# A graph network on one core: one histogram operand made as signs on ScalarE, and scatters of the last two octets gated tile by tile

## The chip, the cores and the metric

One core of a Trainium2 chip runs the whole kernel. The metric is device time in microseconds of one execution. The engines are PE (TensorE), DVE (VectorE), ACT (ScalarE), POOL (GpSimd, which here issues indirect gathers and scatters and little else) and SP (SyncE, which issues the plain transfers). Each works through its own instruction list in order and waits on semaphores; what stands behind a waiting instruction waits too.

## The reference, cut to what matters

There are 100,000 nodes with 64 features and 25,000 edges, sorted by destination. The first layer needs the out-degree and in-degree of every node as scales:

```python
mask = (src != dst).astype(in_feat.dtype)
out_deg = jax.ops.segment_sum(mask, src, num_segments=N) + 1.0
in_deg = jax.ops.segment_sum(mask, dst, num_segments=N) + 1.0
inv_out = jax.lax.rsqrt(out_deg)[:, None]
...
x = x + _L0_gnn_ref(h, L0_gnn_W1, L0_gnn_b1, L0_gnn_W2, L0_gnn_b2, src, dst)
h = jnp.maximum(_layernorm(x, axis=-1), 0.0)
x = x + _L1_gnn_ref(h, edge_attr_64, edge_attr_128, ..., src, dst)
```

Most nodes have no incoming edge. They go through the dense part of both layers alone; the nodes that are a destination get message sums on top and are written again, over the dense result.

## The kernel before, in words

The edges are cut into 196 tiles of 128, and eight tiles are an octet; with two extra tiles of destinations that lie across row ends there are 198 tiles of destination rows in 25 octets (the last has six). The nodes are 98 blocks of 1024 rows.

**The first part** (lines 284 to 1031) ends in a barrier of all engines. Two things go on in it at once.

The first is the histograms. A node number is split into a low part (which of 256 rows) and a high part (which of 392 columns). For every tile DVE makes four one-hot tiles in f16: two of width 256 in `hot_lo` (L961, L962) and two of width 392 in `hot_hi` (L964 for the destination, L965 for the source). PE multiplies them, four matmuls of 392 columns a tile (L620), which add up in four PSUM banks that are kept for the whole loop: banks 0 and 1 the destination counts, 2 and 3 the masked source counts. `hot_lo` and `hot_hi` have four slots (`GROUP`), so DVE can be at most four tiles ahead of PE: it waits for `s_hist`.

The second is the destination rows of octet `o`. POOL gathers them with one indirect transfer a tile (L522) into a ring of four octets. PE turns them (`step_to`, L590), ACT copies (`step_oxc`, L698), PE centers (`step_co`, L599), ACT squares and takes the positive part (`step_or`, L704 and L705), PE sums and multiplies by the weights (`step_wo`, L609 and L613), ACT and DVE make the scale (`step_or0`, L711 and L713; `step_newton`, L948 to L955), and ACT writes the result (`step_yd`, L719). PE puts the steps of one octet among ten tiles of the histogram (a decade, `DUE = 10`): the turning after tile 10(o+1), the centering two tiles and the multiplication five tiles after that. Nineteen octets lie inside the histogram loop (`OWN_IN_HIST`), six behind it. SP stores the gathered rows of octet `o` and then the results of octet `o-3`, in that order, so a late gather delays the result store behind it; ACT needs the store of octet `o-2` before it writes octet `o`.

Behind the loop DVE waits for `s_hist_end`, copies the counts, ACT makes a first inverse root of the out-degrees from banks 2 and 3 (`step_scale0`, L727 and L731), DVE refines it (L1002 to L1006), sums counts up (L1013) and cuts the scales into bf16 parts (L1020 to L1025), and PE and ACT turn these in 13 groups (L652, L736) among the last octets.

**The second part** starts after the barrier with POOL's gathers (L2385). Dense work on the 98 blocks is spread over its stages B, C and D and a closing stage E. SP stores block `c` of the dense result when `S["o"]` says it is there (`store_out`, L1831), and `confirm` (L1833) waits for that store to land and counts `s_stored` up. `confirm` runs two blocks behind (`CONFIRM = 2`). POOL then scatters the destination rows over the dense result (L2456), one indirect transfer a tile. Each octet first waits until `s_stored` has reached the block of its last destination, which `step_due` (L855 to L859) put into `chunks_due`:

```python
pool.wait_ge(s_stored, pool.value_load(chunks_due[:, o:o + 1], min_val=1, max_val=NBLK))
```

Of the kernel before, what the change touches and what calls it, by code (L numbers as in the profile page):

```python
# [4 lines left out]
ALU = mybir.AluOpType  # L5
# [25 lines left out]
def gnn_kernel(nc, x, src, dst, radial, edge_h, gW1, gb1, gW2, gb2,  # L31
# [66 lines left out]
    with ExitStack() as ctx:  # L98
# [34 lines left out]
        chunks_due = sb("chunks_due", [1, NO], I32)  # L133
# [160 lines left out]
        with ExitStack() as ph:  # L294
# [13 lines left out]
            s_hot, s_hist, s_hist_end = sem("s_hot"), sem("s_hist"), sem("s_hist_end")  # L308
            s_pp, s_pre, s_scale_ln, s_scale0, s_cols, s_tst = (
# [39 lines left out]
            due_f = sb("due_f", [1, NO], I32)  # L349
# [14 lines left out]
            ln_out = sb("ln_out", [P, NC])  # L364
            scale0 = sb("scale0", [P, NC])
# [32 lines left out]
            with nc.Block() as block:  # L398
# [129 lines left out]
                def _(pe):  # L528
# [143 lines left out]
                def _(act):  # L672
# [12 lines left out]
                    act.wait_ge(s_total, 1)  # L685
                    act.activation(root[:], cnt[:, 1], ACT.Ln, bias=1.0).then_inc(s_cl, 1)
                    act.wait_ge(s_cl, 1)
                    act.activation(cnt0[:], root[:], ACT.Exp, scale=-0.5).then_inc(s_c0, 1)
                    act.wait_ge(s_w, 16 * W_LOADS)
                    half_softplus(sb3_col[:], (rest[0:D, 0, 0:1], rest[0:D, 1, 0:1]), 0)  # L690
                    act.wait_ge(s_rest_p, 1)
                    half_softplus(bank[6][:, 0:D], (rest[:, 2, :], rest[:, 3, :]), 3)
# [30 lines left out]
                    def step_scale0():  # L723

                        act.wait_ge(s_hist_end, 1)
                        for h in range(2):
                            last = act.activation(blocks(ln_out[:])[:, :, 4 * h:4 * h + 4],  # L727
                                                  bank[2 + h][:, 0:HC].rearrange("p (b j) -> p b j", j=4), ACT.Ln, bias=1.0)
# [10 lines left out]
                    for o in range(NO):  # L739
                        if o == OWN_IN_HIST:  # L740
                            step_scale0()
                        if o <= OWN_IN_HIST:
                            step_oxc(o)
                            step_or(o)
                        if OWN_IN_HIST <= o < NO - 1:
                            step_oxc(o + 1)
                        step_or0(o)
                        if OWN_IN_HIST <= o < NO - 1:
# [8 lines left out]
                def _(dve):  # L757
# [41 lines left out]
                    link(dve.tensor_copy(hi_f[:], bits_a[:]))  # L799
                    dve.wait_ge(s_const, 1)  # L800
# [52 lines left out]
                    def step_due():  # L853

                        link(dve.tensor_copy(due_f[:, 0:NO - 1],  # L855
# [1631 lines left out]
```

## Time and profile before

| | |
|---|---|
| median of three runs | 1792.34 us (1788.96 to 1795.77) |
| the profiled execution's own time | 1791.1 us |
| its span | 1789.5 us |
| first part, start of the span to the last store of a result | 0 to about 331 us |
| busy over the span | PE 77%, DVE 69%, POOL 70%, ACT 46% |
| mean granted TensorE clock | 0.892 |

A share over the whole span mixes stages with different limits. In the rows below, times are microseconds from the start of the span, and a row of a timeline gives the start, the time taken, the engine, the line and what is done. Instructions of one engine overlap a little, so the time from one start to the next is what an instruction costs its engine, and it is shorter than the duration beside it.

### The profile page before, as it was taken

To read this page: it belongs to the slowest core of one execution; us is meant where nothing else is said; L and a number is where in the kernel's file an instruction comes from. 1 tells how busy PE (TensorE), PEld (TensorE's weight loads), DVE (VectorE), ACT (ScalarE), POOL (GpSimd) and SP (SyncE) were. 2 spreads that over 40 slices of the span, in tenths; PEclk is the share of its full clock that TensorE was granted. 3 is DMA by queue.
4 is the path that set the end of the run, shared out by engine and by line. 5 is a ranking of instruction groups with operands and counts; after the bars stand their busy time and mean duration, and the time that the engine had idled before them with its cause. 6 is when DMAs were issued, how large, how long until landed. Compare 5 with 4: busy or idle time off the path is not lost.

```text
span 1789.5 us, 27428 instructions
## 1 busy us (share of the span) xinstructions
PE 1373.3 (77%) x8615; PEld 1056.0 (59%) x8615; DVE 1242.0 (69%) x2998; ACT 821.1 (46%) x1906; POOL 1251.0 (70%) x1211
## 2 busy tenths in 40 slices
PE   3799885567556688888877678967887887779993
PEld 1466553335434467767666556746777776657772
DVE  6999873138678866666667567856675676688883
ACT  0233324465455444444333233424565565566662
POOL 5888777477777777777077777547777567776733
PEclk9899997678788799999888889979898899899997
DMA  1232233687677467777576557854453544233431
GB/s 47 52 69 56 69 71 71 193 240 218 183 203 213 122 150 178 180 177 167 135 202 175 163 164 195 221 146 112 135 144 101 129 136 116 64 109 130 138 110 47
DMA packets 446072, 247.49 MB, mean 138 GB/s; under 512 B 363261, under 2 KB 391228, under 8 KB 445780
## 3 DMA queue, kind: packets, MB, share of 16 engines
q1 hardware_dynamic: 408168, 214.47, 43.6%
q0 software_dynamic: 37760, 31.26, 7.6%
q8 instruction: 71, 1.16, 0.3%
q14 instruction: 73, 0.60, 0.1%
HBM read 155.46 MB, written 91.69 MB: 138 GB/s over the span
## 4 chain that ended last, share of the span: by engine, by line
PE 37%; POOL 18%; issue 11%; ACT 7%; DVE 7%; DMA 1%; POOLq 0%; ACTq 0%; DVEq 0%; SPq 0%
POOL p_cio L2385 11%; POOL p_xs L2394 6%; PE bank_e L1391 5%; PE bank_fl L1380 4%; PE bank_e L1266 4%; PE bank_e L1243 3%; PE bank_d L1266 3%; PE bank_d L1281 2%; PE bank_d L1292 2%; PE bank_e L1527 2%; PE bank_e L1483 2%; PE bank_d L1254 2%; PE bank_e L1444 1%; PE bank_e L1416 1%; PE bank_e L1429 1%
## 5 line engine op out<-in xcount | busy, mean ns | idle before, releaser
L2394 POOL DMA_INDIRECT p_xs<-table_x,p_code_x x196 | 205.4, 1048 | 109.8 <-issue 57.6
L522 POOL DMA_INDIRECT p_own<-in_x_dram,p_dst_u x198 | 237.1, 1198 | 64.3 <-issue 60.0
L2456 POOL DMA_INDIRECT out_dram<-p_res,out_u x198 | 204.2, 1031 | 110.1 <-issue 62.8
L2394 POOL DMA_INDIRECT p_xs<-table_h,p_code_c x196 | 204.2, 1042 | 99.1 <-issue 59.4
L2385 POOL DMA_INDIRECT p_cio<-table_c,row_u x196 | 197.4, 1007 | 80.6 <-issue 59.4
L2394 POOL DMA_INDIRECT p_xs<-in_x_dram,src_u x196 | 197.7, 1009 | 59.7 <-issue 59.7
L620 PE MATMUL bank<-p_hot_hi,p_hot_lo 128*128 128x392 f16 x784 | 150.7, 341 | 21.0 <-DVE p_hot_hi L965 20.5
L620 PEld LDWEIGHTS bank<-p_hot_hi,p_hot_lo 128*128 128x128 f16 x784 | 76.0, 100 | 89.1 <-DVE p_hot_hi L965 35.0
L1266 PE MATMUL bank_d<-gW,p_h1T 128*128 128x128 f32 x784 | 112.9, 291 | 2.7 <-DVE p_h L2068 2.6
L1266 PEld LDWEIGHTS bank_d<-gW,p_h1T 128*128 128x128 f32 x784 | 106.7, 207 | 4.8 <-issue 4.0
L1292 PE MATMUL bank_d<-p_hsT,gW 128*128 128x512 f32 x196 | 103.9, 612 | 4.0 <-ACT p_hsT L1607 4.0
L1391 PE MATMUL bank_e<-p_y,p_seg 128*128 128x64 f32 (+1 forms) x784 | 101.5, 287 | 0.0
L1391 PEld LDWEIGHTS bank_e<-p_y,p_seg 128*128 128x128 f32 x784 | 100.8, 208 | 0.0
L1607 ACT ACTIVATE p_res<-bank_e 128x512 f32<-128x512 f32 (+1 forms) x75 | 44.2, 589 | 107.6 <-PE bank_e L1335 99.2
L2034 DVE TENSOR_REDUCE p_var<-p_sq 128x8 f32<-128x512 f32 x98 | 67.0, 683 | 36.5 <-ACT p_sq L1625 35.6
L2068 DVE SCALAR_TENSOR_TENSOR p_h<-bank_d,p_rel 128x512 f32<-128x512 f32 x98 | 67.3, 687 | 33.9 <-PE bank_d L1307 31.4
L1640 ACT ACTIVATE p_rel<-bank_d 128x512 f32<-128x512 f32 x98 | 58.2, 594 | 53.4 <-PE bank_d L1295 53.4
L1380 PE MATMUL bank_fl<-p_seg,p_y 128*128 128x100 f32 x392 | 77.4, 352 | 0.0
L1243 PE MATMUL bank_e<-ident,p_hs 128*128 128x128 f32 x392 | 66.6, 297 | 13.4 <-DVE p_hs L2047 8.2
L1307 PE MATMUL bank_d<-bias,ones 65*128 65x512 bf16 x98 | 39.8, 406 | 47.2 <-ACT p_rel L1645 47.2
L1625 ACT ACTIVATE p_sq<-p_xT 128x512 f32<-128x512 f32 x53 | 33.2, 627 | 80.0 <-DVE p_xT L2058 79.9
L1483 PE MATMUL bank_e<-p_xs,p_seg 128*128 128x128 f32 (+1 forms) x392 | 59.0, 316 | 12.1 <-DMA p_xs<-table_h,p_code_c 12.1
(379 smaller groups left out, 3680.6 us busy)
## 6 DMA issues: line engine op xcount, KB each, us to landing
p_seg<-seg_d SPq DMA_DIRECT2D x72, 512.0 KB, 5.3
p_xin<-in_x_dram SPq DMA_DIRECT2D x97, 256.0 KB, 3.1
out_dram<-p_ot SPq DMA_DIRECT2D x97, 256.0 KB
p_res<-in_edge_attr_dram SPq DMA_DIRECT2D x24, 512.0 KB
p_res<-dst_rows SPq DMA_DIRECT2D x24, 512.0 KB, 6.4
seg_d<-p_seg SPq DMA_DIRECT2D x24, 512.0 KB, 7.0
table_h<-p_res SPq DMA_DIRECT2D x48, 256.0 KB, 3.8
table_x<-p_res SPq DMA_DIRECT2D x48, 256.0 KB, 3.9
```

What stands on the lines that cost most here:

```text
L522: pool.indirect_dma_start(own[:, o % VO, t * D:(t + 1) * D], None, x, bass.IndirectOffsetOnAxis(ap=dst_u[:, n:n + 1], axis=0), bounds_chec ...
L620: last = pe.matmul(bank[b][:, 0:HC], hot_lo[:, n % GROUP, b // 2, (b % 2) * P:(b % 2 + 1) * P], hot_hi[:, n % GROUP, b // 2, :], start=Fal ...
L1243: last = pe.transpose(e0[:, q * P:(q + 1) * P], rows[:, q * P:(q + 1) * P], ident[:])
L1266: pe.matmul(to[:, q * P:(q + 1) * P], rows[:, q * P:(q + 1) * P], w[:], start=(q == 0), stop=False, skip_group_check=True)
L1292: pe.matmul(d2[:], gW1_2[:], hsT[:], start=True, stop=False, skip_group_check=True)
L1380: last = pe.matmul(fl[:, at:at + 4 * (REPEAT // 2)].rearrange("p (r t k) -> p r t k", t=2, k=2), rows(q), seg[:, g % VS, 2 * q:2 * q + 2, ...
L1391: last = pe.matmul(e3[:, t * D:to], seg[:, g % VS, t, :], y[:, o % 2, t // 2, at:at + to - t * D], start=(t == 0), stop=False, skip_group_ ...
L1483: last = pe.matmul(e3[:, t * D:to], seg[:, (2 * NO + o) % VS, t, :], xs[:, g % VG, t * D:to], start=True, stop=True)
L2068: dve.scalar_tensor_tensor(h2[:], d3[:], SLOPE, rel2[:], ALU.mult, ALU.add).then_inc(S["h2"], 1)
L2385: pool.indirect_dma_start(cio[:, n, :], None, table_c, bass.IndirectOffsetOnAxis(ap=row_u[:, n:n + 1], axis=0), bounds_check=last_c, oob_i ...
L2394: pool.indirect_dma_start(xs[:, g % VG, t * D:(t + 1) * D], None, table, bass.IndirectOffsetOnAxis(ap=rows[:, n:n + 1], axis=0), bounds_ch ...
L2456: pool.indirect_dma_start(out, bass.IndirectOffsetOnAxis(ap=out_u[:, n:n + 1], axis=0), res[:, n, :], None, bounds_check=last_node, oob_is ...
```

## The change

In the first part, the fourth one-hot tile (source, high part) is no longer made by DVE. ACT makes a tile of signs in its place, from `iota_hi` and a bias `half_up = 0.5 - hi`: +1 where the column is at or above the source's high part, -1 below. The matmul is the same. Bank 2 and 3 now hold sums of signs, and behind the loop DVE halves them and takes differences of neighbouring columns, which gives the counts (`deg`). ACT's list is written anew: one sign for every tile, and the octet steps put among them by tile number. PE waits for both `s_hot` and `s_signs`.

In the second part, `chunks_due` has an entry for every tile. Octets 0 to 22 wait once, as before, for their last tile's block; the 8 and 6 tiles of octets 23 and 24 wait each for its own. `CONFIRM` is 1 and the confirming of a block stands ahead of the next block's store.

```diff
-                        dve.tensor_scalar(hot_hi[:, t, 0, :], iota_hi[:], hi_f[:, 1, n:n + 1], None, ALU.is_equal)
-                        dve.tensor_scalar(hot_hi[:, t, 1, :], iota_hi[:], hi_f[:, 0, n:n + 1], None,
+                        dve.tensor_scalar(hot_hi[:, t, 0, :], iota_hi[:], hi_f[:, 1, n:n + 1], None,
                                           ALU.is_equal).then_inc(s_hot, 1)
...
+                    dve.tensor_scalar(half_up[:], hi_f[:, 0], -1.0, 0.5, ALU.mult, ALU.add).then_inc(s_half_up, 1)
...
                     for n in range(T):
                         pe.wait_ge(s_hot, n + 1)
+                        pe.wait_ge(s_signs, n + 1)
...
+                    def step_signs(n):
+                        act.wait_ge(s_hist, n + 1)
+                        act.activation(hot_hi[:, n % GROUP, 1, :], iota_hi[:], ACT.Sign,
+                                       bias=half_up[:, n:n + 1]).then_inc(s_signs, 1)
...
-                    for o in range(NO):
+                    for n in range(T):
+                        step_signs(n)
+                        if n == 8:
+                            step_rest()
+                        if n % DUE == 2 and n >= DUE:
+                            step_oxc(n // DUE - 1)
+                        if n % DUE == 4 and n >= DUE:
+                            step_or(n // DUE - 1)
+                        if n % DUE == 7 and n >= DUE:
+                            step_or0(n // DUE - 1)
+                        if n % DUE == 1 and n >= 2 * DUE:
+                            step_yd(n // DUE - 2)
...
                     dve.wait_ge(s_hist_end, 1)
+                    for h in range(2):
+                        last = dve.tensor_scalar(upto_hi[:, h], bank[2 + h][:, 0:HC], 0.5, None, ALU.mult)
+                    link(last)
+                    dve.tensor_tensor(deg[:, :, 1:HC], upto_hi[:, :, 1:HC], upto_hi[:, :, 0:HC - 1], ALU.subtract)
+                    dve.tensor_tensor(deg[:, :, 0:1], upto_hi[:, :, 0:1], upto_hi[:, :, HC - 1:HC], ALU.add).then_inc(s_deg, 1)
...
-        CONFIRM = 2
+        CONFIRM = 1
...
+                                if 0 <= c - 5 - CONFIRM < NBLK:
+                                    confirm(c - 5 - CONFIRM)
                                 if 0 <= c - 5 < NBLK:
                                     store_out(c - 5)
                                 if c + LEAD < NBLK:
                                     fetch_x(c + LEAD)
-                                if 0 <= c - 5 - CONFIRM < NBLK:
-                                    confirm(c - 5 - CONFIRM)
...
                     for c in range(TICKS - 5, NBLK):
+                        confirm(c - CONFIRM)
                         store_out(c)
...
                         pool.wait_ge(S["res"], o + 1)
-                        pool.wait_ge(s_stored, pool.value_load(chunks_due[:, o:o + 1], min_val=1, max_val=NBLK))
-                        pool.sem_inc(s_turn, 1)
                         for t in range(nt2(o)):
                             n = o * J + t
+                            if o >= NO - 2 or t == 0:
+                                due = n if o >= NO - 2 else n + J - 1
+                                pool.wait_ge(s_stored, pool.value_load(chunks_due[:, due:due + 1], min_val=1, max_val=NBLK))
+                                pool.sem_inc(s_turn, 1)
```

## Rows read from the trace of the kernel before

**Rows 1.** Busy time by stage: start:end, length, engines, clock, DMA share, GB/s.

```profile
123.00:184.00 61.00, 60.65 (x384) 39.77 (x382) 60.59 (x267) 23.42 (x78) 49.72 (x38) 1.00 0.27 63
```

**Rows 2.** POOL's gathers grouped, windows 60 to 190, 190 to 262, 262 to 314.

```profile
L522 POOL DMA_INDIRECT p_own<-in_x_dram,p_dst_u x82 | 108.2, 1319 | 25.0 <-issue 25.0
...
L522 POOL DMA_INDIRECT p_own<-in_x_dram,p_dst_u x50 | 58.5, 1170 | 15.2 <-issue 15.2
...
L522 POOL DMA_INDIRECT p_own<-in_x_dram,p_dst_u x39 | 40.7, 1045 | 11.9 <-issue 11.9
```

**Rows 3.** Waits: total us, times, longest; windows 264:331, 20:335, 186:264.

```profile
PE bank L590 <- DMA p_own<-in_x_dram,p_dst_u: 14.3, 3, 7.5
...
SPq L438 <- DMA p_own<-in_x_dram,p_dst_u: 235.3, 24, 13.4
...
PE bank L599 <- ACT p_oxT L698: 9.8, 6, 2.7
```

**Rows 4.** Timeline of DVE: first operation of tiles 12 and 20; one tile later.

```profile
60.32 0.29 DVE L961 TENSOR_SCALAR p_hot_lo<-iota_lo,p_lo_f 128x256 f16<-128x256 f16 x1
...
69.33 0.28 DVE L961 TENSOR_SCALAR p_hot_lo<-iota_lo,p_lo_f 128x256 f16<-128x256 f16 x1
...
126.79 0.27 DVE L961 TENSOR_SCALAR p_hot_lo<-iota_lo,p_lo_f 128x256 f16<-128x256 f16 x1
...
127.47 0.31 DVE L965 TENSOR_SCALAR p_hot_hi<-iota_hi,p_hi_f 128x392 f16<-128x392 f16 x1
127.70 0.30 DVE L961 TENSOR_SCALAR p_hot_lo<-iota_lo,p_lo_f 128x256 f16<-128x256 f16 x1
```

**Rows 5.** Timeline of POOL: two gathers inside the histogram loop.

```profile
128.28 1.53 POOL L522 DMA_INDIRECT p_own<-in_x_dram,p_dst_u  x1 [0.30 <-issue]
130.11 1.52 POOL L522 DMA_INDIRECT p_own<-in_x_dram,p_dst_u  x1 [0.30 <-issue]
```

**Rows 6.** Timeline of PE: one decade, from one octet's turning to the next.

```profile
124.84 0.60 PE L590 MATMUL bank<-ident,p_own 128*128 128x128 f32 x4
...
127.54 2.15 PE L620 MATMUL bank<-p_hot_hi,p_hot_lo 128*128 128x392 f16 x12
129.53 1.03 PE L609 MATMUL bank<-halves,p_osqT 128*128 128x100 f32 x8
...
131.31 3.48 PE L620 MATMUL bank<-p_hot_hi,p_hot_lo 128*128 128x392 f16 x20
134.63 0.60 PE L590 MATMUL bank<-ident,p_own 128*128 128x128 f32 x4
```

**Rows 7.** Timeline of ACT: squares, then two 392-wide operations back to back.

```profile
127.74 0.60 ACT L704 ACTIVATE p_osqT<-bank 128x512 f32<-128x512 f32 x1 [1.66 <-PE bank L599]
...
269.70 0.93 ACT L727 ACTIVATE p_ln_out<-bank 128x392 f32<-128x392 f32 x2
```

**Rows 8.** Timeline behind the loop: counts read, scales cut, octet 22 copied, last ACT operation.

```profile
264.60 1.36 DVE L994 COPY p_both<-bank 128x392 f32<-128x392 f32 x2 [5.91 <-PE bank L640]
...
284.87 0.97 DVE L1025 TENSOR_TENSOR p_io_cut<-p_io_rest,p_io_cut 128x784 bf16<-128x784 f32 x1
...
298.49 0.60 ACT L698 ACTIVATE p_oxT<-bank 128x512 f32<-128x512 f32 x1 [4.82 <-PE bank L590]
...
330.49 0.31 ACT L736 ACTIVATE ioT<-bank 128x128 bf16<-128x128 f32 x1
```

**Rows 9.** ScalarE's table load, grouped by line over the span.

```profile
L673 ACT ACT_TABLE_LOAD x1 | 1.3, 1283 | 7.3 <-PEq L284 7.3
```

**Rows 10.** The end: last block made, scatters of octets 23 and 24, last store.

```profile
1764.52 0.98 POOL L2456 DMA_INDIRECT out_dram<-p_res,out_u  x1 [22.73 <-SPq L1835]
...
1766.12 0.69 DVE L2074 TENSOR_TENSOR p_ot<-p_h,p_xin 128x512 f32<-128x512 f32 x1
...
1781.25 0.98 POOL L2456 DMA_INDIRECT out_dram<-p_res,out_u  x1 [0.30 <-issue]
...
1766.84 2.02 DMA out_dram<-p_ot
```

More of the change, by code:

```diff
@@ L364, in gnn_kernel @@
             ln_out = sb("ln_out", [P, NC])
+            half_up = sb("half_up", [P, T])
+            upto_hi = sb("upto_hi", [P, 2, HC])
+            deg = sb("deg", [P, 2, HC])
             scale0 = sb("scale0", [P, NC])
@@ L684, in _, with step_rest @@
                     act.wait_ge(s_const, 4)
[L685 to L692, printed above, removed]
+                    act.wait_ge(s_half_up, 1)
+                    def step_signs(n):
+                        act.wait_ge(s_hist, n + 1)
+                        act.activation(hot_hi[:, n % GROUP, 1, :], iota_hi[:], ACT.Sign,
+                                       bias=half_up[:, n:n + 1]).then_inc(s_signs, 1)
+                    def step_rest():
+                        act.wait_ge(s_total, 1)
+                        act.activation(root[:], cnt[:, 1], ACT.Ln, bias=1.0).then_inc(s_cl, 1)
+                        act.wait_ge(s_cl, 1)
+                        act.activation(cnt0[:], root[:], ACT.Exp, scale=-0.5).then_inc(s_c0, 1)
+                        act.wait_ge(s_w, 16 * W_LOADS)
+                        half_softplus(sb3_col[:], (rest[0:D, 0, 0:1], rest[0:D, 1, 0:1]), 0)
+                        act.wait_ge(s_rest_p, 1)
+                        half_softplus(bank[6][:, 0:D], (rest[:, 2, :], rest[:, 3, :]), 3)
                     def step_oxc(o):
@@ L723, in step_scale0 @@
                     def step_scale0():
-                        act.wait_ge(s_hist_end, 1)
+                        act.wait_ge(s_deg, 1)
                         for h in range(2):
                             last = act.activation(blocks(ln_out[:])[:, :, 4 * h:4 * h + 4],
-                                                  bank[2 + h][:, 0:HC].rearrange("p (b j) -> p b j", j=4), ACT.Ln, bias=1.0)
+                                                  deg[:, h].rearrange("p (b j) -> p b j", j=4), ACT.Ln, bias=1.0)
                         last.then_inc(s_scale_ln, 1)
@@ L737, in step_ioc @@
                                        bank[k % 2][:, 0:n * P], ACT.Copy).then_inc(s_ioc, 1)
-                    for o in range(NO):
+                    for n in range(T):
[10 more added lines that the diff above has]
+                            step_yd(n // DUE - 2)
+                    step_or0(OWN_IN_HIST - 1)
+                    step_yd(OWN_IN_HIST - 1)
+                    for o in range(OWN_IN_HIST, NO):
                         if o == OWN_IN_HIST:
                             step_scale0()
-                        if o <= OWN_IN_HIST:
                             step_oxc(o)
                             step_or(o)
-                        if OWN_IN_HIST <= o < NO - 1:
+                        if o < NO - 1:
                             step_oxc(o + 1)
                         step_or0(o)
-                        if OWN_IN_HIST <= o < NO - 1:
+                        if o < NO - 1:
                             step_or(o + 1)
@@ L853, in step_due @@
                     def step_due():
[L855 to L859 removed]
+                        link(dve.tensor_copy(due_f[:], dst_last[0:1, 1:T]))
+                        link(dve.tensor_scalar(due_f[:], due_f[:], 10, None, ALU.logical_shift_right))
+                        dve.memset(chunks_due[:, T - 1:T2], NBLK)
+                        dve.tensor_scalar(chunks_due[:, 0:T - 1], due_f[:], 1, NBLK, ALU.add, ALU.min)
                     def step_total():
@@ L2008, in _ @@
                     for c in range(TICKS - 5, NBLK):
+                        confirm(c - CONFIRM)
                         store_out(c)
-                    for c in range(TICKS - 5 - CONFIRM, NBLK):
+                    for c in range(NBLK - CONFIRM, NBLK):
                         confirm(c)
```

11 lines of the change are left out of this document (4 added, 7 removed).

## The prediction

> **What bounds the kernel now.** I read the busy time by stage first, then the waits, then timelines of each engine inside the first part, and last the end of the trace. Changes of less than about 0.5% (9 us) can hardly be told from none by a measurement of this kernel.
>
> Inside the histogram loop PE and DVE both look full: 60.65 and 60.59 of 61.00 us, ACT only 23.42 [rows 1]. Busy shares do not say who sets the pace, so take one decade. From one turning to the next PE needs 134.63 - 124.84 = 9.79 us with no gap. Twelve hist matmuls take 129.53 - 127.54 = 1.99 and twenty take 3.32, so a tile is 0.67 us and ten are 6.7; the octet's own steps are the other 3.1 [rows 6]. DVE starts a tile every 0.91 us [rows 4], ten are 9.1, and with three small operations of the scale it comes to about 9.7. So PE is at its floor there, at full clock, and DVE only just keeps up. Taking work from DVE gives nothing in such a decade by itself.
>
> What does the first part wait for at its end? Behind the loop PE waits three times for gathered rows, 14.3 us, and SP's stores of these rows wait 235.3 us for POOL all along [rows 3]. POOL never waits for anybody; its idle time is only the 0.30 us between two gathers. So POOL's chain of 198 gathers is the bound of the first part: octet 22, which ACT copies at 298.49 [rows 8], came late from POOL. Even inside the loop POOL's lateness reaches PE: after 186 us PE waits 9.8 us for ACT [rows 3], and ACT was waiting for result stores that stand in SP's queue behind gathered rows.
>
> And POOL is not at its floor. A gather takes 1045 ns after 262 us, where the loop is over, but 1319 ns from 60 to 190 us and 1170 from 190 to 262 [rows 2]. In the loop two gathers start 1.83 us apart [rows 5], which is twice DVE's tile of 0.91, in place of 1.30. A gather falls in with DVE's tiles: it seems to get through once a tile, and otherwise is held up for some 0.5 us. The Trainium skill ("SBUF — State Buffer", SBUF: two separate sides) gives the reason as a lock: a VectorE operation in a two-port mode shuts GpSimd out and it cannot write descriptors. The trace agrees, with 1.53 against 1.00 us.
>
> **The change in the first part.** Four things add up.
>
> POOL. What can be won at most are the excesses over 1045 ns: 82 x 0.274 + 50 x 0.125 = 28.7 us [rows 2]. What stays: DVE's tile loses its last operation, 127.70 - 127.47 = 0.23 us [rows 4], and is 0.68. Two of these are 1.37 us, against a free gather's 1.30 to 1.35. So a gather locked to DVE's tiles would lose 0.07 and not 0.5. Moreover DVE, now faster than PE, really waits about 2.4 us in each decade. With 0.04 to 0.07 lost on some 135 gathers (5 to 9 us), and about 1 us won before 60 us, POOL ends 20 to 25 us sooner. Bounds: 0 if the excess is not DVE's doing, 29 if all of it goes.
>
> The pace of the loop. ACT pays for a sign as for its nearest row, a 392-wide operation: two take 0.93 us, so 0.38 to 0.47 each, with about 0.5 until the result is there [rows 7]. In a decade these are 4.1 us on top of ACT's 3.9 (23.42 over 6.2 decades) [rows 1], so ACT is 8 of 9.8 us busy: not the bound by its sum. But its list is in order, and PE now waits for it every tile. The tight place is the centering. It ends on PE at 127.54 and ACT's squares start 0.20 later [rows 6, 7]. Squares and positive part hold ACT for about 1.0, then comes the sign of tile n+5, ready 0.5 later: 1.7 to 1.8 after the centering. PE has two tiles, 1.34 us, in hand. So it stands 0.4 to 0.5 us a decade. At the turning, at the scale (Ln and Exp) and at the eight result copies PE has enough tiles in hand by the same count. A decade is then 10.2 to 10.3 us, not 9.79: signs cost 17 decades x 0.45 = 8 us where PE was at its floor.
>
> What the loop gets back. Tile 12 starts on DVE at 60.32 and tile 20 at 69.33 [rows 4]. Until then DVE set the pace: 17 tiles x 0.23 = 3.9 us less (the first three are covered by a wait for a transfer), plus 0.7 for `half_up` and the wider `step_due`, and about 1.4 given back because PE becomes the bound from tile 12. Tile 20 starts at 67.5. Side work of DVE of about 5 us (rows, masks) later in the loop is now covered by the four slots and DVE's slack, and PE's 9.8 us of waits for ACT after 186 us [rows 3] go, since POOL is ahead. So tile 190 comes at 67.5 + 17 x 10.3 = 243, and with the last tiles and a us for what is not covered the loop ends at 253 in place of 264.6 [rows 8].
>
> Behind the loop. Halving two banks is like the copies of 1.36 us for two [rows 8], the difference of 782 columns like the 0.97 to 1.2 of the bf16 cut [rows 8], and a small one: 2.9 us more, all on the chain that ends with the cut scales at 285.84. That chain comes 11.6 - 2.9 = 8.7 us sooner, at 277.1. DVE then makes the scale of octet 20 and ACT writes it (2.2 us), and only then copies octet 22: 279.3 in place of 298.49, 19 us sooner. POOL would allow 20 to 25. So both limits nearly meet, and the first part ends 19 us sooner: from there to ACT's last operation, 32 us, nothing differs.
>
> By the Trainium skill ("ScalarE: Activation LUTs", Rules for kernel authors) an ACTIVATE is about 0.3 us plus 0.83 ns an element, an estimate of 0.63 us for a sign, and it advises VectorE for cheap functions. Rows 7 have less, 0.47 at most. By that rule ACT alone would need over 10 us a decade and the first part would win about 4 us, not 19; it is the third case below.
>
> **The change in the second part.** Scatters of octets 23 and 24 run back to back from 1764.52 to 1781.25, 13 steps of 1.287, and the boundary of the octets, with its load and wait, adds nothing, so twelve more such waits cost nothing either [rows 10]. The first had waited 22.73 us: octet 23 needs 95 blocks confirmed (worked out from the input's destinations), and block 94 was confirmed only after the store of block 96. By the same input the tiles from 184 on need 88, 89 and so on to 97 blocks, one a tile, and the last four (194 to 197) all 98. So ten scatters go out as their blocks land and four remain. The last block is made at 1766.12, its store is issued at 1766.84 and lands 2.02 us later [rows 10]; POOL starts about 0.7 after that, at 1769.6, and the fourth scatter at 1773.4 in place of 1781.25. That is 7.8 us less, and what follows the last scatter stays. Confirming one block earlier puts a wait for landing ahead of a store in SP's queue; landing is 2.0 us and even in the drained end the blocks are over 3 us apart, so it is hidden. If a landing took longer than a block's distance, fetches and stores of SP would stand behind it; nothing in the traffic speaks for that.
>
> **Sum.** 1791.1 - 19 - 7.8 = 1764.3 for the profiled execution, whose own time is 1.2 below the median: 1765.5.
>
> **The rivals.**
> - *As forecast* (0.62): first part 12 to 25 us less, time 1760 to 1773.
> - *Free POOL, no stall for signs* (0.12): if a decade stays near 9.79 and gathers fall to 1.35, the first part wins up to 28: 1756.
> - *Signs dearer* (0.12): each 0.1 us more in a decade costs 1.7 us. At 10.8 to 11.2 us a decade the first part wins 4 to 11 and the time is 1773 to 1781. For it: PE waits for ACT tile by tile. Against it: 2 us of room in ACT's sum.
> - *POOL unchanged* (0.09): gathers stay at 1.3 in the loop, because three of four operations still lock it out or the cause is another. Then POOL's end is what it was, the first part wins 0 to 1, and only the end's 7.8 count: 1784.
> - *Slower* (0.04): signs need another table than Ln and Exp. The trace has one load, 1283 ns, in the whole span [rows 9], so all present functions share a table; whether Sign is in it no row shows. If not, two loads a decade, 2.6 us, stand between wo and the next sign, a decade is 12.8 and the loop ends over 40 us later than I have it: about 1808. From a decade of 11.9 us on the kernel is slower than before.
>
> The Trainium skill ("ScalarE: Activation LUTs", Table sets: the hidden batching unit) names relu, copy, identity and abs as in every set and not sign, so it does not exclude this case.
>
> **How the numbers follow.** The likeliest case gives 1765.5, rounded to 1766. The range leaves out the slower case and part of the unchanged POOL: 1755 to 1782. Faster by over 0.5% (under 1783.4): the first three cases and a part of the fourth, 0.89. Same 0.07. Slower 0.04.
>
> **What would show it.** L522's mean from 60 to 240 us near 1.06 to 1.1 us, and its last gather near 290 in place of 313; DVE's tile of three operations with waits on PE each decade; a PE wait of about 0.4 us for L-sign before tile n+5 of each decade, and a period of 10.2 to 10.3; the sign rows at about 0.5 us and no second table load; the loop's end near 253; the barrier near 315 in place of 334; the last four scatters alone behind the last block. Wrong would be: gathers still at 1.3, or a decade over 10.6, which takes the gain away at 1.7 us for each 0.1; or the end of the first part held by the chain of cut scales although POOL is early.

## The result and the profile after

The changed kernel takes 1775.26 us (median of four runs, 1773.06 to 1776.01) against 1793.64 us (median of four, 1788.96 to 1795.77). The ratio is 0.9899, with a 95% interval of 0.9876 to 0.9922. The forecast was 1766 with a range of 1755 to 1782: the time is in the range, but of 26.8 us forecast 18.4 came. The profiled execution took 1773.06 us, its span is 1771.4 us, 18.1 less than before.

A sum of three places gives these 18.1 us. The first part ends at 323.07 (DVE's memset of `p_zrow`, behind the barrier) instead of 334.44: 11.4 us won. From there to the last block of the dense result it is 1432.7 us instead of 1431.7: 1.0 lost, which can't be told from none: over all the runs below this stretch took 1426 to 1442 us, and two executions of one kernel (e6_ring8 and its repetition) had 1439.4 and 1429.2. From the last block to the last scatter it is 7.48 us instead of 15.13: 7.65 won.

The timeline of DVE after, at the three places of the first part that matter (start, time taken, engine, line; in brackets the wait):

```profile
264.68 1.04 DVE L1019 TENSOR_SCALAR p_upto_hi<-bank 128x392 f32<-128x392 f32 x2 [6.21 <-PE bank L645]
...
286.59 0.97 DVE L1056 TENSOR_TENSOR p_io_cut<-p_io_rest,p_io_cut 128x784 bf16<-128x784 f32 x1
...
323.07 0.11 DVE L2057 MEMSET p_zrow<- 128x64 f32 x1
```

The first row is the loop's end: DVE starts on the counts at 264.68, where before it was 264.60 [rows 8]. Nothing of the 11.6 us forecast for the loop came. The second is the end of the chain of cut scales, 287.56 against 285.84 [rows 8].

POOL's gathers after, grouped over 60 to 190 us and over 190 to 262 us, and the last of them:

```profile
L526 POOL DMA_INDIRECT p_own<-in_x_dram,p_dst_u x98 | 100.8, 1029 | 29.9 <-issue 29.9
...
L526 POOL DMA_INDIRECT p_own<-in_x_dram,p_dst_u x54 | 54.9, 1016 | 18.1 <-issue 14.9 <-PE bank L594 3.1
...
290.40 1.59 POOL L526 DMA_INDIRECT p_own<-in_x_dram,p_dst_u  x1 [0.30 <-issue]
```

1319 and 1170 ns [rows 2] became 1029 and 1016. POOL is now so early that it waits for a free slot of its ring (bank L594), which it never did between 60 and 314 us before.

PE's timeline after, over the same decade as [rows 6]:

```profile
124.96 0.60 PE L594 MATMUL bank<-ident,p_own 128*128 128x128 f32 x4
125.39 0.83 PE L625 MATMUL bank<-p_hot_hi,p_hot_lo 128*128 128x392 f16 x4
126.65 0.82 PE L625 MATMUL bank<-p_hot_hi,p_hot_lo 128*128 128x392 f16 x4 [0.42 <-ACT p_hot_hi L694]
127.31 1.02 PE L603 MATMUL bank<-p_oxT,center 128*128 128x512 f32 x2
128.16 1.49 PE L625 MATMUL bank<-p_hot_hi,p_hot_lo 128*128 128x392 f16 x8
130.10 0.82 PE L625 MATMUL bank<-p_hot_hi,p_hot_lo 128*128 128x392 f16 x4 [0.45 <-ACT p_hot_hi L694]
...
132.55 3.52 PE L625 MATMUL bank<-p_hot_hi,p_hot_lo 128*128 128x392 f16 x20
135.90 0.60 PE L594 MATMUL bank<-ident,p_own 128*128 128x128 f32 x4
```

The decade is 135.90 - 124.96 = 10.94 us, 1.15 more than the 9.79 of before, and two waits for a sign account for it (1.21 us by the count that follows). A wait costs more than its bracket. Tiles start 0.66 us apart when nothing is late; here two starts are 126.65 - 125.39 = 1.26 apart, 0.60 lost for a bracket of 0.42. The rest is overlap: a tile takes 0.82 to 0.83 us, and its last 0.17 overlaps the next tile only when that one is ready. The second loses 130.10 - 128.16 - 1.33 = 0.61.

ACT's timeline in that decade shows why the signs are late:

```profile
124.27 1.73 ACT L733 ACTIVATE p_yd<-bank,p_olr 128x64 f32<-128x64 f32 x8
125.84 0.66 ACT L694 ACTIVATE p_hot_hi<-iota_hi,p_half_up 128x392 f16<-128x392 f16 x1
126.35 0.64 ACT L712 ACTIVATE p_oxT<-bank 128x512 f32<-128x512 f32 x1
126.83 1.17 ACT L694 ACTIVATE p_hot_hi<-iota_hi,p_half_up 128x392 f16<-128x392 f16 x2
128.37 0.60 ACT L718 ACTIVATE p_osqT<-bank 128x512 f32<-128x512 f32 x1 [0.36 <-PE bank L603]
128.86 0.59 ACT L719 ACTIVATE p_oreT<-bank 128x512 f32<-128x512 f32 x1
129.34 1.64 ACT L694 ACTIVATE p_hot_hi<-iota_hi,p_half_up 128x392 f16<-128x392 f16 x3
```

The eight result copies hold ACT from 124.27 on; the sign behind them is done at 126.50, and PE goes on at 126.65. The squares wait for the centering of 127.31; the sign behind them starts at 129.34 and ends about 0.62 later, and PE goes on at 130.10. (Whether a slot of the ring, and not ACT's order, holds a sign back is settled by e11_ring_only below.)

ACT's groups after, by line over the span (busy us and mean ns of one, then idle time before them and what ended it), with its one table load:

```profile
L694 ACT ACTIVATE p_hot_hi<-iota_hi,p_half_up 128x392 f16<-128x392 f16 x196 | 110.2, 625 | 20.0 <-DVE p_half_up L827 12.6 <-PE bank L625 7.3
...
L678 ACT ACT_TABLE_LOAD x1 | 1.3, 1283 | 7.3 <-PEq L284 7.3
```

A sign takes 625 ns, and three of them 1.64, so they start 0.51 apart. It is still the one table load of [rows 9].

Behind the loop, ACT's copies of the turned rows of octets 20 to 22 (PE's line 594) after:

```profile
276.89 0.60 ACT L712 ACTIVATE p_oxT<-bank 128x512 f32<-128x512 f32 x1
...
285.13 0.67 ACT L712 ACTIVATE p_oxT<-bank 128x512 f32<-128x512 f32 x1
...
292.56 0.67 ACT L712 ACTIVATE p_oxT<-bank 128x512 f32<-128x512 f32 x1
```

None of them waits any more, nor do those of octets 23 and 24. Octet 22, which waited 4.82 us and was copied at 298.49 [rows 8], is copied at 292.56, 5.9 us sooner; the rest of the 11.4 us comes after it. The waits behind the loop, 262 to 323 us, say what holds the octets now (us in total, times, longest):

```profile
PE bank L613 <- ACT p_yd L733: 4.9, 2, 2.5
```

It is ACT's list, whose result copies stand between PE's steps. (PE's largest wait there, 8.4 us for ACT's copies of the turned scales, was 9.0 before.) The next row gives 280 to 320 us by engine, with the granted clock third from the right:

```profile
280.00:320.00 40.00, 23.41 (x154) 18.39 (x153) 10.78 (x30) 25.80 (x85) 9.85 (x8) 0.88 0.31 81
```

The clock was 0.88 of full here; before, the same window had 0.75. What that is worth can be read from the distance between the turnings of octets 23 and 24, where no octet waits for POOL any more: 308.61 - 301.33 = 7.28 us after, at a granted clock of 1.00; 8.42 before at 0.86; and, in runs described below, 8.51 at 0.85 (e6_ring8), 8.91 at 0.81 (e11_ring_only) and 9.88 at 0.67 (e6b_ring8_again). DVE's first scale operation of octet 22 comes 7.5 us sooner than before (304.30 against 311.76), that of octet 24 11.2 us sooner (317.49 against 328.70). So up to 3.7 of the 11.4 us are gained after POOL's lateness has ended in both kernels, where the octets only follow each other at different clocks. Whether the changed program brings the higher clock about, or this execution merely had it, stays open.

The end after, DVE and POOL, against [rows 10]:

```profile
1755.72 0.69 DVE L2106 TENSOR_TENSOR p_ot<-p_h,p_xin 128x512 f32<-128x512 f32 x1
...
1755.78 1.49 POOL L2490 DMA_INDIRECT out_dram<-p_res,out_u  x1 [1.87 <-SPq L1866]
...
1759.34 0.98 POOL L2490 DMA_INDIRECT out_dram<-p_res,out_u  x1 [2.07 <-SPq L1866]
...
1763.20 0.98 POOL L2490 DMA_INDIRECT out_dram<-p_res,out_u  x1 [0.31 <-issue]
```

The scatters go out as the blocks land, and four stand behind the last block, as forecast.

### The profile page after: what moved, and what is told of

It is laid out like the page before. It is cut to its first block, busy times and chain, and to the rows that moved or that the text cites. A ratio compares the mean times of both kernels' runs of the same rounds, so it can differ in the third digit from the quotient of the medians.

```text
span 1771.4 us, 27677 instructions
## 1 busy us (share of the span) xinstructions
PE 1358.2 (77%) x8615; PEld 1041.8 (59%) x8615; DVE 1204.1 (68%) x2807; ACT 918.2 (52%) x2102; POOL 1226.6 (69%) x1211
## 4 chain that ended last, share of the span: by engine, by line
PE 38%; POOL 15%; issue 10%; DVE 9%; ACT 7%; DMA 1%; POOLq 0%; DVEq 0%; ACTq 0%; SPq 0%
POOL p_cio L2417 10%; POOL p_xs L2426 5%; PE bank_e L1422 5%; PE bank_fl L1411 4%; PE bank_e L1297 4%; PE bank_e L1274 3%; PE bank_d L1297 3%; PE bank_d L1312 2%; PE bank_d L1323 2%; PE bank_e L1558 2%; PE bank_e L1514 2%; PE bank_d L1285 2%; PE bank_e L1475 2%; PE bank_e L1447 1%; PE bank_e L1460 1%
## 5 line engine op out<-in xcount | busy, mean ns | idle before, releaser
L526 POOL DMA_INDIRECT p_own<-in_x_dram,p_dst_u x198 | 210.0, 1060 | 69.4 <-issue 58.2
L2426 POOL DMA_INDIRECT p_xs<-in_x_dram,src_u x196 | 197.9, 1010 | 59.8 <-issue 59.8
L694 ACT ACTIVATE p_hot_hi<-iota_hi,p_half_up 128x392 f16<-128x392 f16 x196 | 110.2, 625 | 20.0 <-DVE p_half_up L827 12.6
L2100 DVE SCALAR_TENSOR_TENSOR p_h<-bank_d,p_rel 128x512 f32<-128x512 f32 x98 | 67.3, 687 | 33.2 <-PE bank_d L1338 30.7
L988 DVE TENSOR_SCALAR p_hot_lo<-iota_lo,p_lo_f 128x256 f16<-128x256 f16 x196 | 59.9, 306 | 24.2 <-PE bank L625 23.9
```

The costliest lines, as they stand in the source:

```text
L526: pool.indirect_dma_start(own[:, o % VO, t * D:(t + 1) * D], None, x, bass.IndirectOffsetOnAxis(ap=dst_u[:, n:n + 1], axis=0), bounds_chec ...
L694: act.activation(hot_hi[:, n % GROUP, 1, :], iota_hi[:], ACT.Sign, bias=half_up[:, n:n + 1]).then_inc(s_signs, 1)
L2100: dve.scalar_tensor_tensor(h2[:], d3[:], SLOPE, rel2[:], ALU.mult, ALU.add).then_inc(S["h2"], 1)
L2426: pool.indirect_dma_start(xs[:, g % VG, t * D:(t + 1) * D], None, table, bass.IndirectOffsetOnAxis(ap=rows[:, n:n + 1], axis=0), bounds_ch ...
```

## The experiments

The marks of all profiled executions, us. The loop's end is PE's last zero product, the barrier is the `p_zrow` row, the tail is from the start of the last block's last operation to that of the last scatter. Ratios are to the kernel before, run on the same chip.

| kernel | mean gather 60–190, ns | loop end | barrier | between | tail | ratio (95%) |
|---|---|---|---|---|---|---|
| before | 1319 | 264.57 | 334.44 | 69.9 | 15.13 | 1 |
| after | 1029 | 264.65 | 323.07 | 58.4 | 7.48 | 0.9899 (0.9876–0.9922) |
| e1_tail | 1310 | 263.76 | 331.67 | 67.9 | 7.44 | 0.9939 (0.9916–0.9962) |
| e2_signs | 1032 | 264.88 | 324.70 | 59.8 | 15.14 | 0.9932 (0.9908–0.9957) |
| e3b_extra_f16 | 1295 | 268.99 | 336.27 | 67.3 | 7.48 | 0.9974 (0.9955–0.9992) |
| e4_extra_reduce | 1076 | 267.99 | 330.76 | 62.8 | 7.48 | 0.9931 (0.9904–0.9958) |
| e5_half_sign | 1073 | 251.80 | 310.23 | 58.4 | 7.64 | 0.9838 (0.9807–0.9870) |
| e11_ring_only | 1065 | 265.51 | 326.59 | 61.1 | 7.48 | 0.9932 (0.9907–0.9956) |
| e6_ring8 | 1074 | 251.05 | 312.14 | 61.1 | 7.46 | 0.9825 (0.9799–0.9850) |
| e6b_ring8_again | 1072 | 251.63 | 317.16 | 65.5 | 7.47 | 0.9836 (0.9804–0.9869) |
| e9_later2 | 1075 | 251.89 | 310.49 | 58.6 | 7.47 | 0.9807 (0.9780–0.9834) |
| e10_newton | 1044 | 251.21 | 309.98 | 58.8 | 7.46 | 0.9822 (0.9794–0.9849) |

**The two halves alone.** e1_tail is the kernel before with the edits of the second part, e2_signs has the edits of the first part and the old tail:

```diff
 e1_tail, on the kernel before:
-        CONFIRM = 2
+        CONFIRM = 1
+                            if o >= NO - 2 or t == 0:
+                                due = n if o >= NO - 2 else n + J - 1
+                                pool.wait_ge(s_stored, pool.value_load(chunks_due[:, due:due + 1], ...
```

> The second part's edits alone (a wait for every tile of the last two octets, confirming one block later instead of two), histograms as before. Theory: the end alone is worth 7.7 us, so the ratio to before is near 0.9957, the time from the last block made to the last scatter falls from 15.13 to about 7.5 us, and the first part is unchanged (barrier near 334). Rival, that the gain comes from the first part alone or that confirming earlier delays SP's queue: ratio 1.000 or more, with SP waiting for landings.

> The signs on ScalarE alone, second part as before. Theory: the first part ends 11.4 us sooner as in the changed kernel (323.0 in place of 334.4), ratio near 0.9937, and the two parts add up to the 18 us of the whole change. Rival, that the two depend on each other (the second part's pace changes with the end's edits): the sum of both alone differs from 18 us by more than 2 us.

The medians were 1782.62 us for e1_tail and 1781.38 for e2_signs, against 1796.6. Their product, 0.9939 x 0.9932 = 0.987, is the whole's 0.9899 within the intervals. The tail gives its 7.7 us by itself (15.13 to 7.44) and leaves the gathers as they were; its barrier is 2.8 us sooner, which no edit of it touches, at a granted clock of 0.70. The signs alone give the fast gathers and 9.7 us at the barrier. SP does wait for landings now, in e1_tail's waits of SP:

```profile
SPq L438 <- DMA p_own<-in_x_dram,p_dst_u: 227.6, 24, 13.6
...
SPq L1834 <- DMA out_dram<-p_ot: 61.2, 46, 2.5
```

These are 46 waits of 2.5 us at most. The second part is no longer for it: barrier to last block took 1428.8 us here and 1431.7 before.

**Is it DVE's f16 operation that slows a gather, or a busy DVE?** Both kernels give DVE a fourth operation a tile again, beside the signs: e3b_extra_f16 the old one (392 columns, f16) into a spare ring that nobody reads, e4_extra_reduce a reduction of 168 f32 values.

```diff
 e3b_extra_f16:
+                        dve.tensor_scalar(extra[:, t, :], iota_hi[:], hi_f[:, 0, n:n + 1], None,
+                                          ALU.is_equal).then_inc(s_hot, 1)
 e4_extra_reduce:
+                        dve.tensor_reduce(extra[:, n:n + 1], src_f[:, 0:168], AX_X, ALU.max).then_inc(s_hot, 1)
```

> The changed kernel, and VectorE makes the fourth one-hot tile (392 wide, f16) all the same, into a ring of scratch tiles nobody reads. Theory, that VectorE's f16 operations keep GpSimd from issuing: gathers in the histogram loop go back from 1.03 to 1.2 us or more, where the run with a float32 reduction of the same cost had 1.076 and 1.027, the last gather comes at 300 or later in place of 290, and the first part ends at 328 to 334. Rival, that gathers got faster because the loop is slower paced or because work moved to ScalarE: gathers stay below 1.08 us.

> The changed kernel, and VectorE has a fourth operation a tile of about the same cost to it (about 0.23 us), but a float32 reduction of 168 columns to one. Theory, that the kind of the operation matters (only the f16 elementwise ones shut GpSimd out): gathers stay near 1.03 to 1.08 us and the time near 1775. Rival, that it is VectorE's lack of idle time as such: gathers at 1.2 to 1.3 us as with the f16 operation, and the time of that run.

POOL's gathers in e3b_extra_f16, 60 to 190 us and 190 to 262 us:

```profile
L527 POOL DMA_INDIRECT p_own<-in_x_dram,p_dst_u x83 | 107.5, 1295 | 25.8 <-issue 25.0 <-PE bank L595 0.8
...
L527 POOL DMA_INDIRECT p_own<-in_x_dram,p_dst_u x46 | 58.8, 1278 | 14.0 <-issue 14.0
```

The same in e4_extra_reduce, and under it its engines from 184 to 262 us:

```profile
L527 POOL DMA_INDIRECT p_own<-in_x_dram,p_dst_u x96 | 103.3, 1076 | 30.9 <-issue 27.5 <-PE bank L595 3.4
...
184.00:262.00 78.00, 71.54 (x441) 45.09 (x440) 71.11 (x310) 62.87 (x166) 58.66 (x58) 1.00 0.33 73
```

DVE is busy 69.94 and 71.11 of 78 us in the two, and only the f16 operation slows the gathers, by 0.22 us each. So it is the kind of operation, not DVE's load. With slow gathers the stretch from loop to barrier is 67 to 70 us (before, e1_tail, e3b_extra_f16), with fast ones 58 to 63, in one run 65.5: that is where POOL's gain arrives. Pairs with nearly the same granted clock from 280 to 320 us show it free of the clock: 69.9 before against 62.8 in e4_extra_reduce, both at 0.75, and 67.3 in e3b_extra_f16 at 0.80 against 61.1 in e11_ring_only at 0.79. So fast gathers alone are worth 6 to 7 us there. The loops of both e3b and e4 end 3 to 4 us later than after, which no further run took apart; DVE is again nearly as full as before. That is why e4_extra_reduce took 1782.31 us and not the 1775 expected, with its gathers fast.

Both speeds stand close together in POOL's timeline of e3b_extra_f16:

```profile
129.93 1.00 POOL L527 DMA_INDIRECT p_own<-in_x_dram,p_dst_u  x1 [0.30 <-issue]
...
132.58 1.56 POOL L527 DMA_INDIRECT p_own<-in_x_dram,p_dst_u  x1 [0.30 <-issue]
134.45 1.53 POOL L527 DMA_INDIRECT p_own<-in_x_dram,p_dst_u  x1 [0.30 <-issue]
```

DVE runs its four operations a tile through all of this without a pause, a tile about 0.92 us after the last. Slow gathers start 1.87 us apart, close to two tiles; free ones among them keep their 1.30. DVE's rows under the gather of 134.45:

```profile
134.33 0.31 DVE L992 TENSOR_SCALAR p_hot_hi<-iota_hi,p_hi_f 128x392 f16<-128x392 f16 x1
134.56 0.32 DVE L994 TENSOR_SCALAR p_extra<-iota_hi,p_hi_f 128x392 f16<-128x392 f16 x1
134.79 0.28 DVE L989 TENSOR_SCALAR p_hot_lo<-iota_lo,p_lo_f 128x256 f16<-128x256 f16 x1
134.99 0.34 DVE L990 TENSOR_SCALAR p_hot_lo<-iota_lo,p_lo_f,keep 128x256 f16<-128x256 f16 x1
```

The gather starts 0.12 us after line 992. All 28 gathers of 1.45 to 1.57 us between 60 and 190 us stand like it: each starts 0.08 to 0.13 after that line, and the 28 such gathers of the kernel before start 0.07 to 0.13 after its line 964. So where in DVE's tile a gather starts decides whether it is slowed. The same place costs less where the operations behind it differ: 1.28 to 1.29 us where line 989 doesn't follow 994 at once; 1.06 to 1.14 in the changed kernel, which has no fourth operation (0.07 to 0.13 after line 991); and 1.09 to 1.11 in e4_extra_reduce, where line 994 is the reduction (0.08 to 0.10 after line 992), as here:

```profile
133.46 1.10 POOL L527 DMA_INDIRECT p_own<-in_x_dram,p_dst_u  x1 [0.30 <-issue]
```

Of the others, that of 129.93 starts 0.21 after line 992 and took 1.00, while those that start 0.33 to 0.42 after it took 1.24 to 1.31. Which step inside a gather is held, and by which of the operations behind line 992, stays open.

The f16 type isn't the mark, either. The last gather of the changed kernel, at 290.40, took 1.59 us, and this f32 product of two SBUF operands ran under it:

```profile
289.88 1.22 DVE L1059 TENSOR_TENSOR out_scale<-p_both 128x784 f32<-128x784 f32 x1
```

It ends at 291.10, 0.89 before the gather. Another, at 282.33, took 2.56 us under three casts from f32 to bf16 that ended at 284.02, 0.87 before it.

**What a sign costs the loop.** e5_half_sign makes only the first 196 of the 392 columns of the signs; the other half stays 1.0, so the out-degrees are left out of the computation in part.

```diff
-                        act.activation(hot_hi[:, n % GROUP, 1, :], iota_hi[:], ACT.Sign,
+                        act.activation(hot_hi[:, n % GROUP, 1, 0:HC // 2], iota_hi[:, 0:HC // 2], ACT.Sign,
...
+                    dve.memset(hot_hi[:], 1.0)
```

> The changed kernel with signs made for the first 196 of 392 columns only (the other half of each sign tile keeps a constant, so the out-degrees are left wrong). Theory, that the size of a sign on ScalarE (0.51 us apart, 0.62 until it is there) makes PE wait twice in a decade: at half the width a sign costs some 0.35 apart, both waits go, the decade is 9.8 to 10.0 in place of 10.94, the loop ends near 248 in place of 264.6 and the first part near 310, set by GpSimd's last gather near 285 or by what follows the loop. Rival, that the decade is stretched by something else (a wait for VectorE, the changed order of ScalarE's list): it stays above 10.5 us.

ACT's group, and PE's timeline over a decade, in e5_half_sign:

```profile
L694 ACT ACTIVATE p_hot_hi<-iota_hi,p_half_up 128x196 f16<-128x196 f16 x196 | 77.3, 453 | 22.3 <-DVE p_half_up L828 12.7 <-PE bank L625 9.6
```

```profile
122.26 0.60 PE L594 MATMUL bank<-ident,p_own 128*128 128x128 f32 x4
122.69 1.49 PE L625 MATMUL bank<-p_hot_hi,p_hot_lo 128*128 128x392 f16 x8
...
124.88 1.49 PE L625 MATMUL bank<-p_hot_hi,p_hot_lo 128*128 128x392 f16 x8
126.65 0.82 PE L625 MATMUL bank<-p_hot_hi,p_hot_lo 128*128 128x392 f16 x4 [0.28 <-DVE p_hot_hi L992]
...
132.41 0.60 PE L594 MATMUL bank<-ident,p_own 128*128 128x128 f32 x4
```

A sign 172 ns shorter removes the first wait, and the second, expected to go too, still loses 126.65 - 124.88 - 1.33 = 0.44 us in place of 0.61: 10.15 us a decade, and the loop ends 12.9 us sooner. (The bracket of the second names DVE, whose tile ended at 126.52. That one fills a slot that PE had just freed, so it is ahead of the tile that PE waited for; the sign behind ACT's squares ended at about 126.50, and the same wait in the loop's last decade, at 248.52, is put down to ACT.)

**Ring and order.** e6_ring8 gives the one-hot ring eight slots and puts all of ACT's octet steps three signs later in its list; e9_later2 puts them two later; e11_ring_only has the ring and the old list.

```diff
-        GROUP = 4
+        GROUP = 8
+                    LATER = 3
-                    for n in range(T):
-                        step_signs(n)
-                        if n == 8:
+                    for i in range(T + LATER):
+                        if i < T:
+                            step_signs(i)
+                        if i == 8:
                             step_rest()
+                        n = i - LATER
                         if n % DUE == 2 and n >= DUE:
```

> The changed kernel with eight slots for the one-hot tiles in place of four and ScalarE's octet steps placed three signs later, so that PE has more tiles in hand while ScalarE works on an octet. ScalarE needs about 9.4 us a decade by its sum. Theory: the decade falls from 10.94 to 9.8 to 10.0, the loop ends 16 to 19 us sooner, and the first part 8 to 14 us sooner, until GpSimd's gathers bind again; time about 1765, ratio to before near 0.984. Rival: ScalarE is the bound by its sum and its waits (10.9), or GpSimd binds at once; the first part ends within 2 us of the changed kernel's.

> The same with the octet steps two signs later in place of three. Theory: with three, the copy before the centering comes 0.2 to 0.4 us too late for PE in each decade (10.17 for a floor of 9.79). With two that wait goes: decade 9.8, loop end near 244, and the first part 3 to 6 us sooner unless GpSimd's gathers (the last at 285) bind. Rival: the sign of a tile behind the result copies becomes late instead and the decade stays at 10.1 or more.

> The changed kernel with the ring of one-hot tiles eight deep instead of four, ACT's list left as it is. The run with both (ring of eight and the octet's steps three signs later) had a decade of 10.17 us in place of 10.94. Theory A, the order of ACT's list is what holds PE: ACT's squares stand ahead of the sign of tile n+5 and wait for the centering on PE, so a deeper ring, which only lets ACT and DVE run ahead where ACT is not already held by PE, changes nothing there: a decade of 10.8 to 10.94, loop end 262 to 265, time like the changed kernel's, ratio 0.988 to 0.992. Theory B, the ring's depth alone was the limit (four slots full while ACT could have been further ahead): a decade of about 10.2, loop end 250 to 252, ratio 0.981 to 0.984.

PE's timeline over a decade in e6_ring8:

```profile
121.33 0.60 PE L594 MATMUL bank<-ident,p_own 128*128 128x128 f32 x4
...
123.45 1.12 PE L603 MATMUL bank<-p_oxT,center 128*128 128x512 f32 x2 [0.19 <-ACT p_oxT L714]
...
131.50 0.60 PE L594 MATMUL bank<-ident,p_own 128*128 128x128 f32 x4
```

And in e11_ring_only:

```profile
120.02 0.82 PE L625 MATMUL bank<-p_hot_hi,p_hot_lo 128*128 128x392 f16 x4 [0.45 <-ACT p_hot_hi L694]
...
127.51 0.82 PE L625 MATMUL bank<-p_hot_hi,p_hot_lo 128*128 128x392 f16 x4 [0.42 <-ACT p_hot_hi L694]
...
130.96 0.82 PE L625 MATMUL bank<-p_hot_hi,p_hot_lo 128*128 128x392 f16 x4 [0.45 <-ACT p_hot_hi L694]
```

With order and ring the decade is 10.17 us, where 9.8 to 10.0 was expected, and the kernel 1763.73 us; with the ring alone it is 130.96 - 120.02 = 10.94 us, the same two waits to a hundredth. So the order of ACT's list is what holds PE: the deeper ring only makes room to change the order. (The new order with the ring of four wasn't run.) The signs of e6_ring8 take 623 ns, so both roads work, a shorter sign or an earlier one. e9_later2 was to take away the last 0.19 us wait and didn't, 122.16 to 132.33 is again 10.17: that theory fell. A reading that fits, though no run tested it: ACT's time between PE's scale product and its centering is about 5.3 us by its own rows, PE's 5.1, and shifting all steps together leaves that distance as it is. Its ratio, 0.9807 at 1761.7 us, is the lowest of all, though not told apart from e6_ring8's.

**Again, and what is left behind the loop.** e6b_ring8_again is e6_ring8 once more. e10_newton is e9_later2 with DVE's scale of octet 18 ahead of the degree work instead of behind it:

```diff
+                    for o in range((T - DUE - 9) // DUE + 1, OWN_IN_HIST):
+                        step_newton(o)
                     dve.wait_ge(s_hist_end, 1)
```

> The kernel with eight slots and ScalarE's octet steps three signs later, once more, beside its two descendants on one chip. Theory: ratio to before 0.982 to 0.985 as the first time, a decade of 10.17 us, loop end near 250.

> The run with two signs later, and VectorE makes the scale of octet 18 before it turns to the degrees behind the loop, where ScalarE waited 5.3 us for it. Theory: what follows the loop starts 3 to 4 us sooner and the first part ends 2 to 4 us sooner than with two signs later alone, if gathers allow. Rival: GpSimd's last gather (285) binds and nothing is won.

The repetition gave 1764.65 us, ratio 0.9836, so the gain stands; but its profiled barrier is 5 us later than e6_ring8's with the loop's end the same, at a granted clock of 0.67 from 280 to 320 us where e6_ring8 had 0.73. A difference of 5 us behind the loop in a single profile is thus no evidence on a program. In e10_newton ACT's wait of 5.3 us for DVE's scale is gone (0.64 left), but the barrier moved 0.5 us where 2 to 4 were expected, and the ratio, 0.9822, is not told from e9_later2's. The wait may have been off the chain; since the granted clock from 280 to 320 us was 0.71 here and 0.80 in e9_later2, a gain of a few us could also be hidden, and which it was is not shown.

**The tail in two.** Both are the kernel before plus one edit, one run each. e7_confirm confirms one block behind, ahead of the next store, and keeps the wait per octet:

```diff
-        CONFIRM = 2
+        CONFIRM = 1
...
+                            if t == 0:
+                                due = min(n + J - 1, T2 - 1)
```

e8_tiles waits tile by tile in the last two octets and still confirms two blocks behind:

```diff
+                            if o >= NO - 2 or t == 0:
+                                due = n if o >= NO - 2 else n + J - 1
```

> Before, with only the confirming of stores moved one block ahead; the last octets still wait once each. Theory: octet 23 starts when block 94 has landed, about 5 us sooner relative to the last block made, octet 24 when the last block has landed; the last scatter is 11 to 12 us after the last block is made (15.13 before, 7.5 with both). Rival, that earlier confirming is the whole gain: 7.5 us.

> Before, with only the waits tile by tile in the last two octets; stores are confirmed two blocks behind as before. Theory: blocks 94 to 97 are confirmed within some 3 us of each other at the end, so the last scatters run back to back from a little before the last block has landed: last scatter about 8.5 us after the last block is made (15.13 before, 7.5 with both, 10.3 with the confirming alone).

The tail was 1781.60 - 1771.34 = 10.26 us with the confirmation alone and 1784.59 - 1776.23 = 8.36 with the tile waits alone, against 15.13 with neither and 7.44 with both. Tile waits do most of it; with them the earlier confirmation adds 0.9 us. The confirmation alone was expected to leave 11 to 12 us and the tile waits alone about 8.5.

## Why the prediction came out as it did

**POOL: right.** The gathers should fall to 1.06 to 1.1 us and the last come near 290; they fell to 1.03 and it came at 290.40. That DVE's operation was the cause was argued then and is shown by e3b_extra_f16 against e4_extra_reduce. The "0.04 to 0.07 lost" was near (1029 ns against 1000 undisturbed), though the place in DVE's tile at which a gather starts, which sets the loss, was not part of it. The Trainium skill ("SBUF — State Buffer", SBUF: two separate sides) has this lock; these runs agree, with 1295 ns against 1076.

**The term that was mis-sized: the price of a sign and the stall it makes.** "ACT pays for a sign as for its nearest row, a 392-wide operation: two take 0.93 us, so 0.38 to 0.47 each, with about 0.5 until the result is there." It is 0.51 and 0.62. The row taken was one that reads PSUM and writes f32 behind the loop; it was the nearest in width only, and its pair hid that the second operation starts before the first has ended. From it followed the other miss, that at the turning and the eight result copies "PE has enough tiles in hand": there PE stands once too, by 0.60 us, and by 0.61 where 0.4 to 0.5 was forecast. The mechanism, ACT's list in order, was right, and e11_ring_only and e6_ring8 show it; the size was 1.15 us a decade and not 0.45. 17 decades x 0.7 = 12 us is the whole difference between a loop end of 253 and 264.65; up to tile 20 the sum was right, DVE started it at 68.14 where 67.5 was forecast. (ACT's own 3.9 us a decade in that sum is 23.42 / 6.2 = 3.8; nothing hangs on it.) That the loop ended where it did before is chance: what it won elsewhere and what the signs cost came out equal.

The Trainium skill ("ScalarE: Activation LUTs", Rules for kernel authors) had 0.3 us plus 0.83 ns an element, an estimate of 0.63 us; the prediction gave that case a chance of 0.12, and the duration is what happened. The two widths run here agree: 625 ns at 392 columns, 453 at 196, which is 0.88 ns a column and 0.28 us beside. The prediction's "over 10 us a decade" for ACT by that rule did not come: the signs start 0.51 apart, and ACT is busy 49.84 of 61 us (123 to 184), which is 8.9 of 10.94.

**Behind the loop: half right.** The new degree work made the chain of cut scales 1.7 us longer, against 2.9 in the sum. The barrier came 11.4 us sooner with no time won in the loop; 6 to 7 us of it are what fast gathers give at like clocks, and up to 3.7 go with the higher clock of this execution. The forecast of 19 supposed both limits to move together; as the loop didn't move, what follows its end and ACT's steps became the bound, and octet 22 was copied at 292.56, not 279.3. That the end follows the loop now is what e5_half_sign and e6_ring8 show: a loop end 13 us sooner brings a barrier 11 to 13 us sooner (5.9 in e6b_ring8_again, at the lower clock).

**The tail: right.** 7.65 us against 7.8, and e1_tail has it alone. The first of the last four scatters starts 3.62 us after the last block's operation (1759.34 - 1755.72), where the sum had 3.5.

**The rivals.** The time lies in the case "signs dearer" (10.8 to 11.2 us a decade, 1773 to 1781), whose decade, 10.94, is also met. This is luck in part: the likeliest case, 1760 to 1773, was missed, and the range held the time because it took that rival in. By the rival's own price, 1.7 us for each 0.1 of a decade, 10.94 in place of 10.25 would have left 7.3 us of the first part's 19, and 11.4 came. POOL unchanged is out by the gathers, free POOL without a stall by the decade, a second table by the single load.

## What to carry to other kernels

Price an operation on an engine by a row of the same kind (source, type and width), and take both of its times: the distance from start to start for the engine's sum, and the full duration for whoever waits. When an engine gets a share of work that another consumes tile by tile, write out its list between two items that wait for the consumer: a deeper ring gives nothing until the list's order uses it, and here ring and order together turned a gain of 1.0% into one of 1.6 to 1.9%. And find out which of an engine's operations disturbs its neighbour before taking work from it at large.

## What the runs showed of the hardware

An indirect gather's issue takes 1.00 us when nothing disturbs it. Beside four f16 one-hot operations a tile it takes up to 1.57 us, and all gathers of 1.45 to 1.57 start 0.07 to 0.13 us into the first of the two 392-wide ones (28 in e3b_extra_f16, 28 before); from the same place it takes 1.06 to 1.14 with three such operations and 1.09 to 1.11 with an f32 reduction as the fourth (DVE busy 71.11 of 78 us). Two single rows after have 2.56 us under casts from f32 to bf16 and 1.59 under an f32 product. The mean from 60 to 190 us was 1029 ns with three f16 operations a tile and 1295 with four. A late operand costs PE about 0.17 us beyond the idle time shown, since the overlap of consecutive matmuls is lost as well. The granted clock of the sparse stretch from 280 to 320 us lay between 0.67 and 0.88. Executions with the same first part differ by 0.05 to 0.06 (before and e1_tail 0.75 and 0.70, after and e2_signs 0.88 and 0.83, e6_ring8 twice 0.73 and 0.67); the larger difference between the first two pairs may be the program's, which no run isolates.
